# An MLP over 128 points per pixel: fourth product, sigmoid and shared banks moved by one depth

### What is the reference?

```python
f = _lrelu(_conv1x1(x, sw1, sb1))            # 128 -> 64 channels
f = _lrelu(_conv1x1(f, sw2, sb2))            # 64 -> 32
f = _conv1x1(f, sw3, sb3)                    # 32 -> 16
feat = concat([broadcast f over 128 depths, points])     # 17 channels, 128 points per pixel
h = _lrelu(_conv1x1(feat, mw1, mb1))         # 17 -> 32
h = _lrelu(_conv1x1(h, mw2, mb2))            # 32 -> 32
h = _lrelu(_conv1x1(h, mw3, mb3))            # 32 -> 16
sdf = jax.nn.sigmoid(_conv1x1(h, mw4, mb4))  # 16 -> 1
x = x + sdf
```

### Which lines change?

The last fourth product of a chunk (v = 3) is issued in depth 3 of the next chunk instead of depth 2. The sigmoid goes to the start of depth 4 instead of depth 3. VectorE's shared banks are those of depths 2, 4 and 6 instead of 1, 3 and 5.

```diff
-SHARED = (1, 3, 5)
+SHARED = (2, 4, 6)
@@ TensorE, layer1
                     if k in (5, 7):
                         mm4(t, (k - 5) // 2)
-                    if k in (1, 2) and not first:
-                        mm4(t - 1, k + 1)
+                    if k in (1, 3) and not first:
+                        mm4(t - 1, (k + 3) // 2)
@@ ScalarE, layer1
                 for k in range(NG):
-                    if k == 3 and not first:
+                    if k == 4 and not first:
                         sdf(t - 1)
```

### What did one profiled run look like?

How to read it: one execution, slowest core, us unless ns; L and a number is a source line. 1 busy time by engine, 2 the same in 40 slices (tenths; PEclk the granted TensorE clock), 3 DMA queues, 4 the chain that set the end, 5 groups by cost and what they waited for, 6 DMA issues and landing times. The chain is left out here.

```text
span 9271.2 us, 446057 instructions
## 1 busy us (share of the span) xinstructions
PE 8803.9 (95%) x199698; PEld 3701.4 (40%) x199698; DVE 8562.9 (92%) x7166; ACT 8039.4 (87%) x12789; POOL 5791.7 (62%) x2582
## 2 busy tenths in 40 slices
PE   7999999999999999999999999899999999999999
PEld 4555555555555555555555555322222222222211
DVE  6999999999999999999999999889999999999998
ACT  6888888888887888888888888799999999999999
POOL 6999999999999999999999999600000000000000
PEclk9999999999999999999999999999999999999999
DMA  3333333333332333333333333211111111110100
GB/s 116 99 95 88 85 82 88 95 97 95 85 88 77 98 98 97 87 86 81 86 84 84 84 86 82 81 34 32 32 34 34 32 32 34 34 32 32 32 23 19
DMA packets 394196, 638.79 MB, mean 69 GB/s; under 512 B 97872, under 2 KB 98610, under 8 KB 391778
## 3 DMA queue, kind: packets, MB, share of 16 engines
q1 hardware_dynamic: 389184, 608.56, 23.7%
q10 hardware_dynamic: 2498, 1.00, 0.0%
q0 software_dynamic: 608, 0.70, 0.0%
HBM read 270.13 MB, written 71.30 MB: 37 GB/s over the span
## 5 line engine op out<-in xcount | busy, mean ns | idle before, releaser
L1216 DVE TENSOR_TENSOR_SCAN arena<-arena,carried,ps 128x512 f32<-128x512 f32 x3968 | 4758.6, 1259 | 283.6 <-PE ps L533 268.3
L1057 POOL TENSOR_TENSOR arena<-arena 128x1024 f32<-128x1024 f32 x2048 | 4828.6, 2450 | 103.3 <-PE ps L544 50.6
L891 ACT ACTIVATE arena<-arena,a_neg 128x512 f32<-128x512 f32 x4096 | 2662.5, 710 | 11.1 <-DVE arena L1216 4.3
L533 PE MATMUL ps<-arena 64*32 64x128 f32 x131072 | 2306.1, 275 | 75.2 <-DVE arena L1216 42.7
L1288 DVE SCALAR_TENSOR_TENSOR arena<-arena,neg_p 128x2048 f32<-128x2048 f32 x1024 | 2352.4, 2346 | 0.7 <-ACT arena L964 0.7
L533 PEld LDWEIGHTS ps<-arena 64*32 64x32 f32 x131072 | 1846.3, 106 | 1205.4 <-DVE arena L1216 675.9
L999 ACT ACTIVATE arena<-ps,b2t 128x1024 f32<-128x1024 f32 (+1 forms) x2048 | 2024.3, 1052 | 208.4 <-PE ps L715 208.4
L715 PE MATMUL ps<-arena,w2s 32*32 32x512 f32 x32768 | 1515.4, 600 | 112.0 <-ACT arena L999 89.7
L1005 ACT ACTIVATE arena<-ps,bm 128x1024 f32<-128x1024 f32 x1024 | 1169.1, 1142 | 2.8 <-PE ps L728 2.8
L728 PE MATMUL ps<-arena,m 64*32 64x512 f32 x16384 | 1127.4, 601 | 4.6 <-ACT arena L1005 0.9
L544 PE MATMUL ps<-arena,sel 128*32 128x512 f32 x8192 | 1010.0, 611 | 58.8 <-POOL arena L1057 51.9
(11 more groups left out here) (141 smaller groups left out, 5842.4 us busy)
## 6 DMA issues: line engine op xcount, KB each, us to landing
arena<-arena SPq DMA_DIRECT2D x4096, 64.0 KB, 2.0
arena<-c_d SPq DMA_DIRECT2D x1024, 128.0 KB, 3.2
xr<-in_x SPq DMA_DIRECT2D x128, 256.0 KB, 3.3
x_d<-xr SPq DMA_DIRECT2D x128, 256.0 KB, 3.4
xs<-x_d SPq DMA_DIRECT2D x128, 256.0 KB, 4.3
xr<-x_d SPq DMA_DIRECT2D x128, 256.0 KB, 3.7
out<-arena SPq DMA_DIRECT2D x128, 256.0 KB, 2.5
xs<-in_x SPq DMA_DIRECT2D x96, 256.0 KB, 3.3
```

The lines of the kernel that those rows point to most:

```text
L533: k = mm(dst, du_t[i % 2][64 * r:64 * r + 64, c, 32 * e:32 * e + 32], diag[gp][64 * r:64 * r + 64, c, j, :], start=True, stop=True)
L891: A(dA[(UNITS * t + m) % DR][:, gi, :], drep[:, e, :], ACT.Exp, scale=a_neg[:, e, 2 * gp + gi:2 * gp + gi + 1]).then_inc(s_dA, 1)
L1057: nc.gpsimd.tensor_tensor(hc[m % CR], H[:, m % HR, :, :], crep[:, 2 * gp:2 * gp + 2, :], ALU.mult).then_inc(s_ch, 1)
L1216: V.tensor_tensor_scan(H[:, m % HR, gi, :], dA[(UNITS * t + m) % DR][:, gi, :], dbu[m % 2].rearrange("p (l g) -> p g l", g=2)[:, gi, :], 0 ...
```

### What were the times without the change?

| what | value |
|---|---|
| time, median of 3 runs (lowest to highest) | 9255.71 us (9253.65 to 9265.3) |
| the profiled execution: its time | 9273.04 us |
| its span | 9271.2 us |
| TensorE busy (matmuls) | 8803.9 us, 95% |
| VectorE busy | 8562.9 us, 92% |
| ScalarE busy | 8039.4 us, 87% |
| GpSimd busy | 5791.7 us, 62% |
| second product, L715 | 32768 matmuls, 1515.4 us busy |
| leaky ReLU on two banks, L999 | 2048 instructions, 2024.3 us busy |
| first hidden layer, L1288 | 1024 instructions, 2352.4 us busy |

### What was predicted before the run?

TensorE, ScalarE and VectorE were taken as nearly level, time being lost in depths long on one engine and short on another. 0.9 us less 0.2 us, 0.7 us x 128 chunks = 90 us, gave 9165 us, range 9100 to 9230.

### Did it help?

The edit saved 0.87% of the run time.

| | before | after |
|---|---|---|
| median of the timed runs | 9260.38 us (4 runs) | 9186.96 us (4 runs) |
| ratio, with its 95% interval | | 0.9913 (0.9901 to 0.9926) |
| span of the profiled execution | 9271.2 us | 9187.9 us |
| of it from the first operation of the MLP layer (L1288) to the end | 3317.5 us | 3240.5 us |
| mean chunk of the MLP layer, 6100 to 9100 us | 25.68 us | 25.08 us |

The kernel became faster by 73 us. The MLP layer of the two profiled executions differs by 77.0 us, and 128 chunks x 0.60 us are 77 us. The first layer, which the change doesn't touch, ended 6.2 us earlier in this execution (5947.44 instead of 5953.68 us).

The account below looks back on a forecast made before the run.

Parts of the forecast that it names:

- long meets long: MLP chunk: fourth products in depths 1, 3, 5, 7, ScalarE short in 2, 4, 6; saves 90 us.
- 0.7 us a chunk, 90 us in all, 9165 us: MLP layer: 0.7 us saved in each of 128 chunks, 90 us together, from 9256 to about 9165 us.
- the net term: The 0.7 us saved per MLP chunk: about 0.9 us of waits gone, 0.2 us coming back.
- The split, 0.9 us of ScalarE's waits gone and 0.2 us back around the sigmoid and in depth 0: ScalarE's waits after depths 5 (0.77 us) and 1 (smaller) go; 0.2 us returns around the sigmoid and in depth 0.
- A stretched second product as a debt: Depth 7 before: second product stretches from 1.22 to 2.00 us, paying back ScalarE's 0.77 us idle in depth 5.
- the risk: VectorE in the MLP layer: its idle share falls from 37 of 400 us to under 30.
- the likeliest case: MLP layer saves 0.7 us a chunk, time about 9165 us; faster by over 0.2% given 0.82.
- The strongest way to slower, 9295 us: VectorE reaches depth 6's bank late every chunk, 0.3 us more each, 9295 us; slower by over 0.2%: 0.09.

### Why was the prediction right, and where its parts were off?

**The main cause.** The MLP layer runs in 128 chunks of eight depths. Each depth has a second product on TensorE, whose banks ScalarE reads; four depths of the eight have a fourth product too, and in three VectorE takes one of the four banks from ScalarE. In the MLP layer TensorE and ScalarE hand four PSUM banks back and forth in every depth, with one buffer, so each depth lasts as long as the slower of the two needs. Before, the kernel had only one depth in a chunk (3) in which TensorE had no fourth product and ScalarE had only three banks; it lasts 2.57 us. After, depths 2, 4 and 6 are such. A depth without a fourth product in which ScalarE has four banks lasts 3.0 us, and one with a fourth product about 3.5 us even where ScalarE is short. Before, VectorE's help in depths 1 and 5 was thus nearly wasted under a fourth product: with all banks on ScalarE these depths last only 0.09 and 0.06 us longer. Two more short depths turned the chunk from 25.63 to 24.91 us. With the fourth product and sigmoid moved alone there was no such depth, and the kernel took 9301.6 us against 9269.4; with the shared banks moved alone there were two, and it took 9241.1.

**That the time would fall because long meets long.** Right, and shown from both sides: half of the change alone makes the kernel slower (ratio 1.0034), the other half gives 28 us of the 73. The gain isn't a sum of the two (that would be 4 us slower), it lies in their fit.

**The size: 0.7 us a chunk, 90 us in all, 9165 us.** 0.72 us (25.63 to 24.91) in a chunk without VectorE's copies of g, so the net term was right there. That was partly luck: of its two parts one was 0.3 us too large and the other 0.2 us too large, with opposite signs (next paragraph). The mean over all chunks was 0.60 us, 77 us of the profiled span, and the timed difference was 73 us: 9187 us.

**The split, 0.9 us of ScalarE's waits gone and 0.2 us back around the sigmoid and in depth 0.** This step was off. Averaged over all chunks ScalarE's wait fell by 0.53 us only (1.48 to 0.95), and in a chunk without copies by 0.62: the 0.19 us after depth 1 went, but after depth 5, 0.34 us of the 0.77 stay, since a depth with a fourth product lasts longer than ScalarE's 3.0 us of work. And nothing came back where it was said to: depth 0 takes 3.58 us in both kernels, and the depth before the sigmoid 3.58 and 3.56. The other 0.1 us of the 0.72 is no wait: ScalarE's instructions cover that much less time in a chunk.

**A stretched second product as a debt.** The prediction read the second product of depth 7 before, 2.00 us long instead of 1.22, as the debt of ScalarE's 0.77 us wait. It isn't one: in the same chunk the second product of depth 5 is as long (1.99 us), and ScalarE has no wait in the two depths before it (3 and 4):

```profile
7531.57 1.99 PE L715 MATMUL ps<-arena,w2s 32*32 32x512 f32 x32
```

Both start in a depth without a fourth product in which ScalarE has four banks (4 and 6), so TensorE is early and its second half waits for ScalarE. In the kernel after, depths 4 and 6 are short on ScalarE, and in a chunk without copies neither product takes over 1.58 us.

**What was missing in the sum: VectorE in every fourth chunk.** That VectorE comes late to its bank was named as the risk, for every chunk, and left out of the likeliest case. It came true in the chunks where VectorE also copies g in depth 5. Between its banks of depths 4 and 6 it then has the two copies, the addition and two first hidden layers, reads its bank of depth 6 late, and depth 7 lasts 4.23 instead of 3.48 us. The same work in the kernel before cost nothing: with copies and addition moved out of depth 5 there, the time stayed (ratio 1.0003). With the copies moved to depth 1 in the kernel after, the time fell to 9170 us (ratio to before 0.9893 instead of 0.9913), about 19 us by the medians, though the intervals of the two ratios still touch. That is nearly the whole distance between the forecast of 9165 and the 9187 measured.

**The strongest way to slower, 9295 us.** It was that VectorE would reach the bank of depth 6 late in every chunk, with nothing won. The lateness came in one chunk of four only; in the other three VectorE reaches its bank in time, and the 0.72 us were won.

The Trainium skill, "Perfetto Trace Analysis", section "Matmuls", advises that independent groups of matmuls rotate through different PSUM banks, so that one group's evacuation overlaps the next group's matmuls. The traces agree as far as they go: with a single set of four banks the next second product waits for ScalarE's reading, 54.5 us of 2200 even in the kernel after. No run here tried a second set.

### What carries over to other kernels?

Where two engines pass one buffer back and forth, add up the maximum of the two over the steps, not the busy time of each: put the extra work of one into the steps where the other is long too, and give a helper's relief to the steps where the other is short. Measure a step from one start to the next on one engine; two or three kinds of step lengths then explain the whole period. After such a shift look at the third engine, in the rare iterations with extra work as well, since what was hidden before may not be now.

### What did the runs show of the hardware?

With the shared banks moved alone, 5 of the 27 chunks with copies take 27.5 to 27.9 us instead of 26.3. In all five the windows view shows TensorE's granted clock at 0.53 to 0.54 for some 3.6 us in depth 7, close to the lower of its two levels (1.2 of 2.4 GHz). In the other 22 the clock at that place is 1.00. One of the five, with the stretches before and behind it:

```profile
core 0: us, PE busy (x) PEld busy (x) DVE busy (x) ACT busy (x) POOL busy (x), PEclk, DMA share, GB/s
7298.00:7303.23 5.23, 4.44 (x84) 0.90 (x80) 5.20 (x6) 4.66 (x5) 0.00 (x0) 1.00 0.37 103
7303.23:7306.86 3.63, 3.63 (x31) 0.42 (x24) 3.63 (x2) 2.23 (x2) 0.00 (x0) 0.53 0.02 5
7306.86:7312.00 5.14, 5.14 (x104) 1.25 (x100) 4.98 (x3) 3.94 (x5) 0.00 (x0) 1.00 0.00 0
```

In that stretch the third product takes 1.96 instead of 1.09 us. Just before it TensorE had waited twice, 0.24 us for ScalarE and 0.55 us for VectorE's bank, and was busy 4.44 of 5.23 us. The 22 chunks at full clock have the same two waits, so the waits alone don't decide it. The Trainium skill, "TensorE: Matmul & The Clock Gate", section "A second HAM failure mode: psum-queue depth-cycling", tells of a bf16 kernel in which short idle times between groups of matmuls make the clock go back and forth between its levels. This fp32 trace agrees in kind, at some 1.6 us a time, 8 us in all five; no run here shows that the waits are the cause. In after the same kind of chunk has 0.24 and 0.23 us of such waits, and no chunk of this length.

The other thing is what a stopped second product looks like: its 32 matmuls take 1.14 to 1.31 us when they run through, and 1.56 to 2.01 us when the second half waits for ScalarE, as the traces of before and after show. That wait is within the time and counts as busy, so TensorE's busy time overstates its work.
